# The sum of the two parts of the rotary embedding on the vector engine, with new orders of issue in both transformer streams

**Profile.** How to read it: one execution, slowest core, us unless ns; L and a number is a source line. 1 busy time by engine, 2 the same in 40 slices (tenths; PEclk the granted TensorE clock), 3 DMA queues, 4 the chain that set the end, 5 groups by cost and what they waited for, 6 DMA issues and landing times. The chain is left out here.

```text
span 658.1 us, 15972 instructions; the slowest of 8 cores (645.5 to 658.1 us)
## 1 busy us (share of the span) xinstructions
PE 478.7 (73%) x6394; PEld 348.1 (53%) x6394; DVE 406.8 (62%) x1051; ACT 292.5 (44%) x853; POOL 363.0 (55%) x407
## 2 busy tenths in 40 slices
PE   2635558898888989938970677988535699777895
PEld 1434135677555667824550566766412368554774
DVE  3034487966788877555438967742645865586633
ACT  0250146875658767302354445432001477254841
POOL 3602499976589997142335864000328794489621
PEclk9877588999999999968995589776655789896887
DMA  8900001110001101000000000000000021001100
GB/s 237 281 4 0 0 17 25 41 34 2 9 17 33 33 19 25 1 2 0 0 1 0 4 5 4 4 4 4 1 0 0 1 49 26 0 1 33 34 9 20
DMA packets 11114, 16.22 MB, mean 25 GB/s; under 512 B 2336, under 2 KB 6304, under 8 KB 10912
## 3 DMA queue, kind: packets, MB, share of 16 engines
q1 hardware_dynamic: 11040, 15.20, 8.7%
HBM read 8.57 MB, written 0.33 MB: 14 GB/s over the span
## 5 line engine op out<-in xcount | busy, mean ns | idle before, releaser
L618 PE MATMUL bank<-wqkv,hT 128*128 128x512 f32 x104 | 68.5, 794 | 22.5 <-DVE hT L310 15.8
L521 ACT ACTIVATE probs<-logits,neg_max 128x128 f32<-128x128 f32 x208 | 80.9, 394 | 6.9 <-DVE neg_max L324 6.8
L253 POOL TENSOR_TENSOR rot_c<-rot_c,rot_s 128x1024 f32<-128x1024 f32 x26 | 61.3, 2357 | 33.8 <-DVE rot_s L367 33.7
L248 POOL TENSOR_TENSOR rnorm<-ss,minus_half 128x16 f32<-128x16 f32 x26 | 76.3, 2934 | 1.3
L492 ACT ACTIVATE sq<-bank 128x1024 f32<-128x1024 f32 x26 | 26.5, 1021 | 95.1 <-PE bank L618 95.1
L230 POOL TENSOR_TENSOR probs<-probs,sums 128x512 f32<-128x512 f32 x52 | 53.8, 1041 | 16.5 <-DVE sums L336 16.5
L259 POOL TENSOR_TENSOR rot_c<-rot_c,rnorm 128x1024 f32<-128x1024 f32 x26 | 49.5, 1902 | 1.3
L618 PEld LDWEIGHTS bank<-wqkv,hT 128*128 128x128 f32 x104 | 23.4, 246 | 49.9 <-issue 30.0
L365 DVE TENSOR_TENSOR rot_c<-bank,rope 128x1024 f32<-128x1024 f32 x26 | 31.8, 1222 | 23.4 <-ACT sq L492 22.9
L709 PE MATMUL bank<-kT,qT 64*64 64x128 f32 x832 | 31.9, 296 | 15.6 <-ACT qT L506 11.1
L725 PE MATMUL bank<-hnT,w 128*128 128x256 f32 (+1 forms) x168 | 40.5, 382 | 3.4 <-DVE rot_s L367 3.3
(11 more groups left out here) (294 smaller groups left out, 1237.3 us busy)
## 6 DMA issues: line engine op xcount, KB each, us to landing
v<-v SPq DMA_DIRECT2D x48, 128.0 KB, 2.3
wqkv<-in_wqkv_dram SPq DMA_DIRECT2D x1, 1536.0 KB, 13.9
rope_raw<-in_rope_dram SPq DMA_DIRECT2D x1, 1024.0 KB, 8.9
w<-in_w_dram SPq DMA_DIRECT2D x1, 682.0 KB, 13.3
a_x<-in_x_own_dram SPq DMA_DIRECT2D x2, 256.0 KB, 4.0
x_res<-in_x_ring_dram SPq DMA_DIRECT2D x1, 512.0 KB, 8.7
wo<-in_wo_dram SPq DMA_DIRECT2D x1, 512.0 KB, 12.9
a_weights<-in_a_w_dram SPq DMA_DIRECT2D x1, 448.0 KB, 4.7
```

Of the source, the lines that this page charges most:

```text
L248: nc.gpsimd.tensor_tensor(f.rnorm[:, g % 4, :], f.ss[:, g % 4, :], mem.minus_half[:, 0:16], ALU.pow).then_inc(sem["rnorm_ready"], 1)
L253: nc.gpsimd.tensor_tensor(f.rot_c[:, g % 2], f.rot_c[:, g % 2], f.rot_s[:, g % 2], ALU.add).then_inc(sem["rot_summed"], 1)
L521: last = nc.scalar.activation(f.probs[:, g % 4, h, :], f.logits[:, g % 2, h, :], ACT.Exp, bias=f.neg_max[:, g % 4, h:h + 1], accum_out=f.s ...
L618: last = nc.tensor.matmul(mem.bank12[:, a * 512:(a + 1) * 512], f.hT[:, c0:c0 + P], mem.wqkv[:, s.layer(g), a * 512:(a + 1) * 512], start= ...
```

**Starting point.**

| | before |
|---|---|
| median time of 3 runs | 660.97 us |
| the profiled execution, slowest core of its own time | 659.94 us |
| span of the profiled core (core 0) | 658.1 us |
| spans of the 8 cores | 645.5 to 658.1 us |
| granted TensorE clock, core 0, mean | 0.836 |
| PE busy | 478.7 us (73%) |
| DVE busy | 406.8 us (62%) |
| POOL busy | 363.0 us (55%) |
| ACT busy | 292.5 us (44%) |
| L253, the sum of the rotation on POOL, 26 times | 61.3 us |
| L248, the power for the norms on POOL, 26 times | 76.3 us |

**Reference program.**

```python
def rotary_xpos(q, k):
    ...
    q = q * cos * scale + rotate_half(q) * sin * scale
    k = k * cos / scale + rotate_half(k) * sin / scale
    return (q, k)
...
def _layer(x, wqkv, qs, ksc, wo, lg, lb, w1, b1, w2, b2):
    b, n, _ = x.shape
    h = shift_token(x)
    qkv = h @ wqkv
    q, k, v = jnp.split(qkv, 3, axis=-1)
    ...
    q = l2norm(q) * qs
    k = l2norm(k) * ksc
    q, k = rotary_xpos(q, k)
    o = local_attention(q, k, v)
    o = o.transpose(0, 2, 1, 3).reshape(b, n, INNER)
    x = x + o @ wo
    h = shift_token(x)
    mu = h.mean(-1, keepdims=True)
    var = h.var(-1, keepdims=True)
    h = (h - mu) / jnp.sqrt(var + 1e-05) * lg + lb
    h = h @ w1 + b1
    a, g = jnp.split(h, 2, axis=-1)
    h = a * jax.nn.gelu(g, approximate=False)
    x = x + h @ w2 + b2
    return x
```

**Patch.** The instruction that adds `rot_s` to `rot_c` (128 partitions x 1024, float32, both in SBUF) is issued by VectorE instead of GpSimd, with the same semaphores around it. All begins of items and groups, all ages, and the order of the lists of stages are new, for all four compute engines and both blocks. Tiles, buffers and every other instruction are the same.

```diff
--- before.py
+++ after.py
@@ -124,10 +124,10 @@
 
 
 STEPS = {
-    8: ([0, 19, 35, 47, 70, 83, 106, 159, 225, 244, 279, 295, 317, 348, 369, 384],
-        [288, 312, 361, 433, 568, 600, 615, 648]),
-    5: ([0, 17, 42, 62, 100, 227, 256, 294, 310, 338],
-        [164, 214, 251, 417, 456, 490]),
+    8: ([0, 18, 35, 54, 74, 92, 110, 166, 245, 268, 305, 321, 342, 377, 396, 414],
+        [287, 304, 366, 440, 614, 626, 660, 691]),
+    5: ([0, 23, 54, 81, 132, 306, 334, 386, 410, 438],
+        [190, 267, 290, 520, 580, 601]),
 }
 
 
@@ -248,11 +248,6 @@
                 nc.gpsimd.tensor_tensor(f.rnorm[:, g % 4, :], f.ss[:, g % 4, :], mem.minus_half[:, 0:16],
                                         ALU.pow).then_inc(sem["rnorm_ready"], 1)
 
-            def rotated_sum(g):
-                pool_wait("rotated", at(g))
-                nc.gpsimd.tensor_tensor(f.rot_c[:, g % 2], f.rot_c[:, g % 2], f.rot_s[:, g % 2],
-                                        ALU.add).then_inc(sem["rot_summed"], 1)
-
             def scale_qk(g):
                 pool_wait("rnorm_ready", at(g))
                 pool_wait("rot_summed", at(g))
@@ -283,13 +278,12 @@
 
             s.run({
                 8: [
-                    (items, 185, norms), (items, 193, scale_qk), (groups, 0, low), (groups, 15, add_bias),
-                    (items, 181, clamp), (items, 229, scale_probs_1), (items, 178, rotated_sum),
-                    (groups, 13, rstd), (items, 233, scale_probs_0)],
+                    (items, 183, scale_qk), (groups, 15, rstd), (items, 221, scale_probs_1), (groups, 0, low),
+                    (groups, 30, add_bias), (items, 223, scale_probs_0), (items, 172, norms),
+                    (items, 168, clamp)],
                 5: [
-                    (groups, 63, add_bias), (items, 69, clamp), (items, 139, scale_probs_0), (items, 75, norms),
-                    (groups, 36, rstd), (items, 63, rotated_sum), (items, 79, scale_qk),
-                    (items, 131, scale_probs_1), (groups, 23, low)],
+                    (items, 39, clamp), (groups, 89, add_bias), (items, 127, scale_probs_0), (groups, 19, rstd),
+                    (groups, 0, low), (items, 40, norms), (items, 54, scale_qk), (items, 112, scale_probs_1)],
             }[s.count])
 
         @block.vector
@@ -366,6 +360,11 @@
                 nc.vector.tensor_tensor(out_s[:, :, :, 0:32], qk[:, :, :, 32:64], table(1, 0), ALU.mult)
                 nc.vector.tensor_tensor(out_s[:, :, :, 32:64], qk[:, :, :, 0:32], table(1, 32),
                                         ALU.mult).then_inc(sem["rotated"], 1)
+
+            def rotated_sum(g):
+                dve_wait("rotated", at(g))
+                nc.vector.tensor_tensor(f.rot_c[:, g % 2], f.rot_c[:, g % 2], f.rot_s[:, g % 2],
+                                        ALU.add).then_inc(sem["rot_summed"], 1)
 
             def kT(g):
                 i = s.place(g)
@@ -442,15 +441,17 @@
 
             s.run({
                 8: [
-                    (items, 144, hT), (groups, 15, normalise), (items, 206, mask_and_max_0), (groups, 21, hnT),
-                    (items, 210, invert_sums_1), (items, 159, rotate), (items, 221, invert_sums_0),
-                    (groups, 79, output), (items, 193, kT), (items, 261, update), (groups, 54, gate),
-                    (items, 168, sum_squares), (groups, 0, stats), (items, 203, mask_and_max_1)],
+                    (items, 166, rotate), (groups, 36, hnT), (groups, 16, stats), (groups, 81, gate),
+                    (items, 220, invert_sums_1), (items, 263, update), (groups, 27, normalise),
+                    (items, 174, rotated_sum), (items, 226, invert_sums_0), (items, 212, mask_and_max_0),
+                    (items, 173, sum_squares), (items, 199, kT), (items, 143, hT), (items, 206, mask_and_max_1),
+                    (groups, 92, output)],
                 5: [
-                    (groups, 20, hnT), (groups, 42, gate), (items, 0, hT), (groups, 1, stats), (items, 61, kT),
-                    (items, 28, sum_squares), (items, 75, mask_and_max_0), (items, 18, rotate),
-                    (groups, 12, normalise), (groups, 61, output), (items, 90, invert_sums_0),
-                    (items, 141, update), (items, 94, invert_sums_1), (items, 75, mask_and_max_1)],
+                    (items, 78, kT), (groups, 29, stats), (items, 53, rotated_sum), (groups, 89, gate),
+                    (items, 113, invert_sums_1), (items, 97, mask_and_max_1), (items, 182, update),
+                    (items, 0, hT), (items, 37, sum_squares), (groups, 53, hnT), (items, 31, rotate),
+                    (groups, 42, normalise), (groups, 113, output), (items, 98, mask_and_max_0),
+                    (items, 128, invert_sums_0)],
             }[s.count])
 
         @block.sync
@@ -541,13 +542,13 @@
 
             s.run({
                 8: [
-                    (items, 225, oT), (items, 190, exps_0), (items, 212, pT_1), (items, 213, pT_0),
-                    (groups, 14, gelu), (items, 169, qT), (items, 178, values), (items, 180, exps_1),
-                    (items, 130, squares)],
+                    (groups, 33, gelu), (items, 142, squares), (items, 225, pT_1), (items, 234, oT),
+                    (items, 204, exps_0), (items, 185, values), (items, 223, pT_0), (items, 195, exps_1),
+                    (items, 181, qT)],
                 5: [
-                    (items, 37, squares), (items, 156, oT), (groups, 59, gelu), (items, 88, qT),
-                    (items, 107, exps_0), (items, 147, pT_0), (items, 144, pT_1), (items, 113, exps_1),
-                    (items, 126, values)],
+                    (items, 5, squares), (items, 131, pT_0), (items, 99, exps_0), (items, 105, values),
+                    (items, 87, exps_1), (groups, 49, gelu), (items, 66, qT), (items, 130, pT_1),
+                    (items, 147, oT)],
             }[s.count])
 
         @block.tensor
@@ -739,17 +740,17 @@
 
             s.run({
                 8: [
-                    (items, 226, transpose_q), (items, 265, transpose_probs_1), (groups, 53, transpose_hn),
-                    (items, 175, transpose_u), (groups, 71, up_gate), (groups, 85, up_value),
-                    (groups, 110, down), (items, 234, sims), (items, 292, out_proj), (items, 225, transpose_k),
-                    (items, 271, transpose_probs_0), (items, 280, values_by_probs), (items, 187, queries_keys),
-                    (items, 236, values), (groups, 30, shift_rows)],
+                    (items, 288, transpose_probs_1), (groups, 58, shift_rows), (items, 203, queries_keys),
+                    (groups, 94, up_gate), (items, 245, transpose_k), (groups, 82, transpose_hn),
+                    (items, 246, transpose_q), (items, 247, values), (groups, 123, up_value),
+                    (items, 306, out_proj), (groups, 134, down), (items, 189, transpose_u), (items, 249, sims),
+                    (items, 286, transpose_probs_0), (items, 295, values_by_probs)],
                 5: [
-                    (groups, 64, down), (items, 99, values), (items, 64, transpose_q),
-                    (items, 117, transpose_probs_1), (groups, 45, up_value), (groups, 31, up_gate),
-                    (items, 3, transpose_u), (groups, 23, transpose_hn), (items, 132, values_by_probs),
-                    (items, 64, transpose_k), (groups, 0, shift_rows), (items, 71, sims),
-                    (items, 15, queries_keys), (items, 144, out_proj), (items, 122, transpose_probs_0)],
+                    (items, 86, transpose_q), (items, 182, out_proj), (items, 167, values_by_probs),
+                    (items, 152, transpose_probs_0), (items, 24, queries_keys), (groups, 63, transpose_hn),
+                    (items, 150, transpose_probs_1), (items, 125, values), (items, 4, transpose_u),
+                    (items, 97, sims), (groups, 86, up_value), (groups, 71, up_gate), (groups, 25, shift_rows),
+                    (items, 83, transpose_k), (groups, 108, down)],
             }[s.count], issued)
 
 
```

**After the run.** The kernel now needs 0.69% less time.

The changed kernel takes 656.2 us (median of 20 runs) against 663.0 us for the kernel before (20 runs in the same sessions): a ratio of 0.9931, 95% interval 0.9907 to 0.9954. It is 0.7% faster. The ratio comes from the fast runs alone; both medians also hold a few slow ones, in which a die ran at a lower clock, and so it isn't their quotient.

A forecast was written before the change was run, and what follows sets the result against it. The prediction took GpSimd to set the pace from 180 to 240 us, the bottleneck mostly moving to VectorE. It summed 660.97 - 1.5 - 4 = 655.5 us, rounded to 656, with a range of 644 to 669 us.

The forecast's parts named there:

- its two gains, 1.5 and 4 us: About 1.5 us from taking the addition off GpSimd, and 4 us from a shorter wait for the scaled q and k.
- GpSimd sets the pace of the first block: From 180 to 240 us GpSimd was taken as the limit, busy for 57.2 of 60 us.
- The addition costs 1.22 us on VectorE: Between 180 and 240 us, about six additions at 1.22 us raise VectorE from 51.3 to 58.6 us; GpSimd falls to 43.
- the relief of GpSimd: In the full 60 us the bottleneck mostly moves to VectorE, so hardly more than 1 to 2 us is gained.
- a shorter chain at four bare places: At the start and end of both blocks, the sum is 1.1 us shorter at some four places: 4 us.
- The new orders get no sign: The new orders of all engines in both blocks can't be priced from rows, so nothing was added for them.
- The strongest way to the other side: VectorE, then fullest, holds work back; additions cost some 10 us, 671 us in all; slower by over 1% had chance 0.24.

**Why the time came out as it did.**

The kernel got 0.7% faster because the sum was moved and the orders were made anew together, and all that is left of the gain lies in the second transformer block. There the new orders save 9.7 us as long as no kernel has to compute the sum; with the sum on VectorE 4.8 us of this are lost again, and with the sum on GpSimd, at the one place that was run, 15.5 us. The old orders lose 7.0 us there by the sum on VectorE and nothing by the sum on GpSimd. With a block's time as the median of the cores (the changed kernel was profiled twice; in the first profile four cores had a lower clock in the first block, so the second is taken):

| | first block | second block |
|---|---|---|
| old orders, sum on GpSimd (before) | 217.2 us | 157.9 us |
| old orders, no sum | 214.3 us | 157.9 us |
| old orders, sum on VectorE | 223.2 us | 164.9 us |
| new orders, sum on GpSimd | 232.9 us | 163.7 us |
| new orders, no sum | 208.0 us | 148.2 us |
| new orders, sum on VectorE (after, second profile) | 217.2 us | 153.0 us |

Along the way from before to after: taking the sum from GpSimd is worth 2.9 and 0 us, the new orders without it 6.3 and 9.7 us, and putting the sum on VectorE costs 9.2 and 4.8 us. That leaves nothing in the first block and 4.9 us in the second. Behind the first block a part is lost: from 15 to 25 us after its end TensorE's granted clock was 0.83 on seven of eight cores before and 0.52 to 0.57 on all cores after, and the stretch between the blocks grew from 202.7 to 204.4 and 206.4 us in the two profiles. Neither half works alone, at the places that were run: with the move alone the kernel took 1.015 times the time of before, with the new orders alone and the sum on GpSimd 1.033 times, with both 0.993.

The prediction, 656 us, met the time by luck: its two gains, 1.5 and 4 us, come from steps that the runs contradict, and what made the gain had no term in it. Of its chances the largest, 0.44, stood on faster by over 1%.

- *GpSimd sets the pace of the first block, as it is busy for 57.2 of 60 us.* Wrong. With the sum left out of the old kernel altogether, GpSimd's load fell from 57.3 to 44.9 us in the fullest 60 us, and the first block fell by 2.9 us, for 38 us of additions less. The whole kernel took 0.999 times as long (0.9967 to 1.0013), as the stretch between the blocks, with a lower clock at its start, grew by 3.0 us. An engine can be busy nearly all the time and still hand over in time: TensorE waited only 5.0 us of 217 for the scaled q and k. This was the first step that failed.
- *The addition costs 1.22 us on VectorE, GpSimd falls to 43 us and VectorE rises to 58.6 us between 180 and 240 us.* Right: median 1.216 us, 44.1 and 57.8 us. The mean was 1.33 us, as the sum at times collides with GpSimd, and so does the clamp, which the prediction didn't have.
- *1.5 us from the relief of GpSimd, and 4 us from a shorter chain at four bare places.* Wrong in sign for the move. With the move alone, old orders kept, the first block grew by 6.0 us and the second by 7.0 us. The four places were a guess: the nine and four waits of GpSimd for the products were counted from 68 to 345 us and from 515 us on, while the blocks lie at 67 to 285 and 487 to 654 us, so that the longest of the second block, 9.2 us and over at 495.6 us, isn't among them, and in the first block none stood in its last 50 us. The chain was priced by the sum alone, and nothing was charged for what stands behind the sum on VectorE: in the second block TensorE waited 10.3 us longer for the copies of k and of the transposed u, on a core where the block grew by 4.4 us.
- *The new orders get no sign.* This is the term that was missing. They were worth 6.3 and 9.7 us with the sum out of the way, and cost 15.7 and 5.8 us with the sum left on GpSimd. The rows couldn't price them, but a zero there hid both the gain and the need for it.
- *The strongest way to the other side: VectorE becomes the fullest engine and the additions cost some 10 us.* That happened, and it cost more: left out of the changed kernel, the sum gave back 9.2 and 4.8 us of blocks, 15.6 us of the whole (ratios to the kernel before of 0.9951 and 0.9714). It didn't decide the sign only because the orders paid for it. The time that the prediction gave for this way, 671 us, lay outside its own range of 644 to 669 us.

The Trainium skill, page "GPSIMD Engine Reference", section 4.1 on engine selection, sends an elementwise addition to VectorE and calls GpSimd about twice as slow with two inputs. The durations here agree, 2.35 against 1.22 us. The time of the kernel doesn't follow from that alone. In the old orders the sum cost 2.9 us of the first block on GpSimd and 8.9 us on VectorE; in the new orders it was 24.9 us on GpSimd and 9.2 us on VectorE.

What stays open: which of the new orders and begins bring the 6.3 and 9.7 us, whether the sum fits on GpSimd in the new orders, or on VectorE in the old ones, at another place than the one run, and why the clock rises later behind the first block.

**What to carry to other kernels.**

Before an operation is moved off a full engine, leave it out and time that: here the 61.3 us of additions on a GpSimd busy for 95% of a stretch were worth 2.9 us in one block and nothing in the other. The price on the engine that takes it over is not its duration alone but also what its fixed order pushes back, so it is worth making the orders anew together with the move; each half alone was a loss here, at the places that were run. And where a kernel is built of stages that share the same change, take it stage by stage: changed in the second block only, the kernel took 652.9 us, and 655.5 us with both changed. And look at the unchanged stretch behind a changed one: the stretch between the two blocks, where not an instruction differed, took 203.4 us with one block changed and 206.4 us with both.

**What the runs showed of the hardware.**

The sum on VectorE and GpSimd's instructions hold each other up. Timeline of the changed kernel in its second profile, core 5: start, duration, instruction; first VectorE, then GpSimd.

```profile
197.78 1.21 DVE L341 TENSOR_REDUCE ss<-sq 128x16 f32<-128x1024 f32 x1
198.90 1.21 DVE L366 TENSOR_TENSOR rot_c<-rot_c,rot_s 128x1024 f32<-128x1024 f32 x1
...
205.56 1.74 DVE L366 TENSOR_TENSOR rot_c<-rot_c,rot_s 128x1024 f32<-128x1024 f32 x1
```

```profile
199.07 1.15 POOL L242 TENSOR_SCALAR ss<-ss 128x16 f32<-128x16 f32 x1 [1.17 <-DVE ss L341]
...
205.18 1.04 POOL L230 TENSOR_TENSOR probs<-probs,sums 128x512 f32<-128x512 f32 x1
206.18 1.22 POOL L242 TENSOR_SCALAR ss<-ss 128x16 f32<-128x16 f32 x1
```

The clamp waits for the sum of squares and starts at 199.07, 0.17 us after VectorE has begun the addition of two SBUF tensors. It ends only 0.11 us behind that: 1.15 us instead of 0.25. At 205.56 it is the other way round: GpSimd is in the scaling of the probabilities until 206.22, and the addition takes 1.74 us instead of 1.21. On all eight cores of this profile 152 of the 208 clamps began during an addition, took 1.15 to 1.23 us and ended 0.11 to 0.12 us behind it; the other 56 took 0.25 us. And 46 additions began during a scaling of the probabilities, with a median of 1.61 us; the 37 that began during the power, 2.93 us long, were not held up (1.19 to 1.23 us). Over all items the clamp's median was 252 ns before, 253 ns with the new orders and the sum on GpSimd, 252 ns with the new orders and no sum, and 1155 ns after and 1153 ns with the move alone: it goes with the sum on VectorE, whatever the order. So each item that is hit, some 19 of 26, pays 0.9 us more in the chain from the sum of squares over the clamp and the power to the scaling, besides the 1.22 us on VectorE. The Trainium skill, page "GPSIMD Engine Reference", section 8, says that GpSimd shares its SBUF interfaces with VectorE and contends with instructions that have two SBUF inputs; by that rule the trace agrees for the clamp and the scaling of the probabilities; it doesn't for the power, during which the addition took its usual 1.22 us. How much of the 9.2 and 4.8 us comes from this, and whether another place for the sum avoids it, was not tried.

The granted clock of TensorE differed between cores of one execution with the same work. Windows of the kernel after, first profile, core 0 and then core 5:

```profile
120.00:130.00 10.00, 9.53 (x134) 7.15 (x132) 9.93 (x16) 7.73 (x28) 9.84 (x8) 1.00 0.12 28
```

```profile
120.00:130.00 10.00, 10.00 (x106) 7.29 (x102) 9.93 (x16) 7.84 (x26) 9.84 (x7) 0.81 0.12 28
```

In the 10 us before, TensorE was busy for 9.64 us on core 0 and 9.55 us on core 5; the clock was already 1.00, the level of 2.4 GHz, on the one, and 0.81, between the levels of 1.2 and 2.4 GHz, on the other. It stayed so until past 180 us and cost core 5 about 4 us of the block (221.4 against 217.3 us). Cores 2, 3 and 4 showed the same and cores 1, 6 and 7 did not; cores 0 to 3 are one die and 4 to 7 the other, so half of each had it. In the second profile of the same kernel no core showed it; in the kernel before cores 0 and 1 did, in windows of the second block from 605 us on.

Behind the first block the same work met two clocks. In the first 15 us after the block's end TensorE was busy for 5.6 us on cores 2 and 3 of the kernel before, and as long on core 3 of the kernel after in its second profile. In the 10 us that followed, the granted clock was 0.83 on core 3 of the kernel before, and 31 matmuls ran; it was 0.52 on the other two, at the level of 1.2 GHz nearly throughout, and 22 matmuls ran. The hundredth matmul behind the block started after 38.7 us on the first and after 40.6 us on the other two. Core 2 of the kernel before had the same block before it as core 3 (217.0 and 217.3 us), so the new order isn't needed for the late rise; but after the change all eight cores had it, in both profiles. What decides it isn't shown.
